# Moving evictions, taps and norm sums in a one-core vision tower: two of seven transposed tiles evicted by VectorE

## The diff under test

VectorE copies tiles 0 and 1 of seven from PSUM to `UC`, inside its loop of norm products, behind products 2 and 3, in the norms from layer 1's first half to layer 4's first half. They count on a semaphore of their own, `uc_dve`. ScalarE copies tiles 2 to 6. The transposes stand behind direct products 2 to 5 as 2, 2, 2 and 1. All 28 taps of the next step stand behind direct product 6. The three rounds of filler matmuls behind the token states are gone. The two sums of the statistics' even and odd halves are `tensor_reduce` over one strided operand, where they were `tensor_tensor` of two. The reciprocal root starts with one instruction, where it had two.

```diff
-TURN = [0, 2, 2, 5, 6, 7, 7, 7]
-FEED = [0, 0, 0, 0, 0, 0, 15, LC]
-PROJECT = [0, 0, 0, 0, 0, 3, 5, 7]
-EVICT = [0, 0, 4, 7, 7, 7, 7, 7]
+TURN = [0, 0, 0, 2, 4, 6, 7, 7]
+FEED = [0, 0, 0, 0, 0, 0, 0, LC]
+PROJECT = [0, 0, 0, 0, 0, 0, 4, 7]
+EVICT = [2, 2, 2, 4, 7, 7, 7, 7]
+LAST_EVICT = [2, 2, 2, 4, 6, 7, 7, 7]
+DVE_UC = 2
 EARLY = 3
 GAP = [1, 1, 1, 1, 1, 1, 6]
-IDLE = [1, 1, 1, 1, 1, 2, 3]
+IDLE = [1, 1, 1, 1, 1, 2, 0]
...
+        def by_dve(r, h):
+
+            return 2 <= r and (r, h) <= (NL + 1, 0)
+
+        def sets_by_dve(r, h):
+
+            return min(max(2 * (r - 2) + h, 0), 2 * NL - 1)
+
+        def evicted(eng, r, h, k):
+
+            if by_dve(r, h) and k < DVE_UC:
+                eng.wait_ge(uc_dve, DVE_UC * sets_by_dve(r, h) + k + 1)
+            else:
+                eng.wait_ge(uc_ready, turned(r, h) + k + 1 - DVE_UC * (sets_by_dve(r, h) + (1 if by_dve(r, h) else 0)))
+
+        def all_evicted(eng, r, h):
+            evicted(eng, r, h, NT - 1)
+            if by_dve(r, h):
+                evicted(eng, r, h, DVE_UC - 1)
...
-                    if n >= 2:
-                        pe.wait_ge(uc_ready, n - 1)
+                    if k >= 2:
+                        evicted(pe, r, h, k - 2)
+                    elif n >= 2:
+                        pe.wait_ge(uc_ready, n - 1 - DVE_UC * sets_by_dve(r, h))
...
                     if p == 0:
-                        pe.wait_ge(uc_ready, turned(l + 1, h) + NT)
+                        all_evicted(pe, l + 1, h)
...
                     if s > 0:
-                        to_uc((s - 1) // 2 + 2, (s - 1) % 2, EVICT[k], EVICT[k + 1])
+                        evict = EVICT if s + 1 < STEPS else LAST_EVICT
+                        to_uc((s - 1) // 2 + 2, (s - 1) % 2, evict[k], evict[k + 1])
...
-                link(v_.tensor_scalar(t.bitcast(I32), v.bitcast(I32), 1, None, ALU.logical_shift_right))
-                link(v_.tensor_scalar(y.bitcast(I32), t.bitcast(I32), -1.0, float(0x5f3759df), ALU.mult, ALU.add))
+                link(v_.tensor_scalar(y.bitcast(I32), v.bitcast(I32), -0.5, float(0x5f3759df), ALU.mult, ALU.add))
...
-                v_.tensor_tensor(by_token(q, h, 0)[:, u], ST[:, h, u, 1], ST[:, h, u, 4], ALU.add).then_inc(summed, 1)
+                v_.tensor_reduce(by_token(q, h, 0)[:, u], ST[:, h, u, 1:5:3], AX.X, ALU.add).then_inc(summed, 1)
...
-                link(v_.tensor_tensor(tmp, ST[:, h, :, 2], ST[:, h, :, 5], ALU.add))
+                link(v_.tensor_reduce(tmp, ST[:, h, :, 2:6:3], AX.X, ALU.add))
...
                 for k in range(NT):
                     t = T[:, k, 8 * h:8 * h + 8, :]
                     v_.tensor_tensor(t, t, rstd[:, k], ALU.mult).then_inc(t_ready, 1)
+                    if by_dve(q + 1, h) and 0 <= k - 2 < DVE_UC:
+                        n = turned(q + 1, h) + k - 2
+                        dve.wait_ge(tp_mm, n + 1)
+                        to, psum = time_order(q + 1, h, k - 2, PS[:, 2 + n % 2, :])
+                        v_.tensor_copy(to, psum).then_inc(uc_dve, 1)
```

More of the change, by code:

```diff
@@ L219, in tower @@
         uc_ready = sem("uc_ready")
+        uc_dve = sem("uc_dve")
         toep = sem("toep")
@@ L685, in win_units @@
                     n = h * UNITS + NT + k
-                    pe.wait_ge(uc_ready, turned(0, h) + k + 1)
+                    evicted(pe, 0, h, k)
                     pe.wait_ge(tok_ev, n - 1)
@@ L765, in project @@
                 w = h * NT + k
-                pe.wait_ge(uc_ready, turned(5, h) + k + 1)
+                evicted(pe, 5, h, k)
                 if w == 1:
@@ L771, in project @@
                 if h == 1:
-                    pe.wait_ge(uc_ready, turned(5, h) + NT)
+                    all_evicted(pe, 5, h)
                 for g in range(HP):
@@ L857, in _ @@
             pe.wait_ge(mlp_in, 16 * 4)
-            pe.wait_ge(uc_ready, turned(6, 0) + NT)
+            all_evicted(pe, 6, 0)
             for q in range(4):
@@ L868, in _ @@
             transposes(6, 1)
-            pe.wait_ge(uc_ready, 7 * UNITS)
+            all_evicted(pe, 6, 1)
             pe.wait_ge(wr_set, 1)
```

## The program it belongs to

```python
h = L0_tok_ref(x, ...)                       # patches, 3 graph layers, linear
h = h + L0_attn_ref(_layernorm(h), ...)      # the mixer, below
h = h + L0_ffn_ref(_layernorm(h), ...)       # top-k tokens through an MLP

def _ssm_layer(h, A, B, C, D):
    Cbar = C.mean(0)
    def step(state, u):
        y = jnp.einsum('bnh,n->bh', state, Cbar) + u @ D.T
        new_state = jnp.einsum('nm,bmh->bnh', A, state) + (u @ B.T)[:, :, None]
        return (new_state, y)
    ...
    y = jax.nn.gelu(y, approximate=False) + h
    return _ln(y)                            # mean and variance over 64 channels

def _L0_attn_ref(x, ...):
    h = x @ Win.T + bin_
    for l in range(4):
        h = _ssm_layer(h, A[l], Bm[l], Cm[l], Dm[l])
    return _ln(h) @ Wout.T + bout
```

## The kernel as it stood

| | |
|---|---|
| median of 3 runs | 666.99 us (659.81 to 667.82) |
| the profiled execution's own time | 664.59 us |
| its span | 662.8 us |
| TensorE matmul busy | 552.6 us, 83% |
| VectorE busy | 451.5 us, 68% |
| ScalarE busy | 277.7 us, 42% |
| GpSimd busy | 164.9 us, 25% |
| mean granted clock of TensorE | 0.909 |
| share of the chain that ended last | PE 56%, DVE 26%, ACT 8%, issue 5% |

### One profiled run, no edit

How to read it: one execution, slowest core, us unless ns; L and a number is a source line. 1 busy time by engine, 2 the same in 40 slices (tenths; PEclk the granted TensorE clock), 3 DMA queues, 4 the chain that set the end, 5 groups by cost and what they waited for, 6 DMA issues and landing times.

```text
span 662.8 us, 12032 instructions
## 1 busy us (share of the span) xinstructions
PE 552.6 (83%) x4561; PEld 464.3 (70%) x4561; DVE 451.5 (68%) x1477; ACT 277.7 (42%) x763; POOL 164.9 (25%) x143
## 2 busy tenths in 40 slices
PE   2698986999987399799889889889838769998876
PEld 2465555999987287687878878878725557666766
DVE  2346563565659869639698788688699958047676
ACT  3443330222121331356866966866917324424330
POOL 6011104000000402213433533443316100601164
PEclk9989797999988599599899999899877879999898
DMA  8865003200000000000020030000000000000027
GB/s 188 180 161 148 4 1 74 41 2 1 1 0 1 0 1 2 0 2 2 1 57 2 2 56 2 1 17 2 0 0 1 0 1 1 1 0 1 1 46 150
DMA packets 35620, 19.14 MB, mean 29 GB/s; under 512 B 33736, under 2 KB 34056, under 8 KB 35560
## 3 DMA queue, kind: packets, MB, share of 16 engines
q1 hardware_dynamic: 34376, 17.87, 12.5%
q0 software_dynamic: 288, 0.27, 0.3%
q10 hardware_dynamic: 896, 0.20, 0.2%
HBM read 11.45 MB, written 3.21 MB: 22 GB/s over the span
## 4 chain that ended last, share of the span: by engine, by line
PE 56%; DVE 26%; ACT 8%; issue 5%; SPq 2%; DMA 2%; POOL 0%; DVEq 0%; ACTq 0%
PE PS L632 10%; PE PS L606 7%; PE PS L624 6%; PE PS L844 6%; DVE POS L1301 6%; PE PS L679 5%; PE PS L706 4%; ACT XTB L966 4%; ACT UC L922 3%; DVE BIG L1293 3%; PE PS L834 3%; PE PS L539 3%; PE PS L527 3%; DMA XS<-in_x 2%; PE PS L516 2%
## 5 line engine op out<-in xcount | busy, mean ns | idle before, releaser
L1301 DVE BATCH_NORM_STATS2 POS<-BIG 112x6 f32<-112x64 f32 x672 | 93.1, 211 | 35.6 <-POOL BIG L1129 34.6
L1129 POOL TENSOR_TENSOR BIG<-BIG,XTB 112x512 f32<-112x512 f32 x56 | 71.3, 1273 | 142.0 <-ACT XTB L966 142.0
L679 PE MATMUL PS<-IDENT,BIG 112*128 112x112 f32 x392 | 62.5, 306 | 46.5 <-DVE BIG L1345 31.9
L966 ACT ACTIVATE XTB<-PS,ZT 112x64 f32<-112x64 f32 x448 | 94.8, 373 | 5.8 <-PE PS L632 5.5
L922 ACT COPY UC<-PS 128x448 f32<-128x448 f32 x98 | 61.1, 681 | 68.2 <-PE PS L679 68.2
L679 PEld LDWEIGHTS PS<-IDENT,BIG 112*128 112x128 f32 x392 | 48.3, 166 | 57.5 <-DVE BIG L1345 41.7
L632 PE MATMUL PS<-SWD,UC 128*112 128x128 f32 x448 | 72.7, 298 | 0.2 <-ACT XTB L966 0.2
L632 PEld LDWEIGHTS PS<-SWD,UC 128*112 128x112 f32 x448 | 57.7, 188 | 7.5 <-issue 1.2
L911 ACT ACTIVATE UC<-XS,BIAS 128x784 f32<-128x784 f32 x24 | 22.6, 947 | 93.8 <-DVE XS L1266 93.8
L844 PE MATMUL PS<-R,XS 128*112 128x128 f32 x448 | 56.3, 288 | 3.4 <-DVE BIG L1453 3.4
L844 PEld LDWEIGHTS PS<-R,XS 128*112 128x112 f32 x448 | 54.8, 190 | 5.7 <-issue 4.9
(11 more groups left out here) (186 smaller groups left out, 859.0 us busy)
## 6 DMA issues: line engine op xcount, KB each, us to landing
XS<-in_x SPq DMA_DIRECT2D x16, 588.0 KB
XS<-R SPq DMA_DIRECT2D x8, 448.0 KB, 8.3
out<-BIG SPq DMA_DIRECT2D x14, 196.0 KB, 3.2
POS<-in_pos SPq DMA_DIRECT2D x1, 392.0 KB, 15.8
R<-in_L_ffn_w SPq DMA_DIRECT2D x4, 64.0 KB, 2.2
out<-BIG SPq DMA_DIRECT2D x2, 112.0 KB, 2.7
out<-BIG SPq DMA_DIRECT2D x2, 84.0 KB, 2.1
CM<-in_L_attn_Dm ACTq DMA_DIRECT2D x4, 32.0 KB, 9.2
```

Of the source, the lines that this page charges most:

```text
L679: last = nc.tensor.transpose(PS[:, b + n % 2, TT * g:TT * g + TT], T[:, k, 8 * h + 2 * g:8 * h + 2 * g + 2, :], IDENT[0:TT, 0:TT])
L966: ins = nc.scalar.activation(GEL[:, n % 2, CH * b:CH * b + CH], PS[0:TT, DIRECT_BANK[u], CH * b:CH * b + CH], ACT.Gelu, bias=ZT[:, s % 2, ...
L1129: g_.tensor_tensor(tv, tv, GEL[:, u % 2, :].rearrange("p (b c) -> p b c", b=8), ALU.add).then_inc(gel_used, 1)
L1301: ins = v_.bn_stats(ST[:, h, 8 * k + b, :], src[:, k, 8 * h + b, :])
```

## Expected

TensorE and ScalarE were taken to pace the steps in turns, VectorE to bound behind them. Some 2 us from steps, 5 from the sum, 1 from roots and 1 from stalls made about 9 us: 658 us, range 648 to 667.

## On the chip

The kernel now needs 2.9% less time.

The kernel took 646.37 us (median of 4 runs, 641.28 to 647.73) against 666.27 us for the kernel before (median of 4, with one run more than the table of the kernel before has; 659.81 to 667.82). The ratio is 0.9705, with a 95% interval of 0.962 to 0.979: faster by 3%.

A forecast was written before the change was run, and what follows sets the result against it.

The forecast's parts named there:

- the clock: Mixer's steps: without fillers and with TensorE idle between pairs, the granted clock might fall every step, 1.7 us in six further steps.
- the step's gain: Mixer's steps: two evictions leave ScalarE, so the taps begin slightly earlier; 0.3 us a step, some 2 us in seven steps.
- The norms behind the steps: Behind the steps, where VectorE bounds: the larger part of the gain, from the sum, shorter reciprocal roots and stalls elsewhere.
- the term of the sum: Norms behind the steps: reading one operand, the tiny sum stops waiting beside GpSimd's adds; 4.0 to 6.5 us, taken as 5.
- the roots: Norms, behind the steps: shorter reciprocal roots give about 1 us.
- stalls elsewhere: Stalls outside the named sums and roots: 1 us won, place not named further.
- The strongest case against: Clock falls in every step and the sum's wait moves to the next two-operand instruction: about 673 us; no separate chance given.
- near 10.0: Mixer's step: the taps, all behind the direct product, begin near 10.0 us, where they effectively began at 9.2 + 1.06.

## Review

### Why the prediction was wrong

The measured 646.4 us lies under the range of 648 to 667 us; 658 us was forecast. The kernel became 3% faster mainly by two things: VectorE's small sums no longer wait for GpSimd in the last norms (5.3 us of the 7.3 us that this stretch became shorter), and each of the mixer's six steps is 0.9 us shorter, because two of the seven evictions left ScalarE, whose program ends last before the taps (5.3 us). The step that failed in the prediction is the size of this second gain, taken as 0.3 us a step; and it had the clock the wrong way round. The profiled span fell by 17.1 us where 9 us were forecast. Of the 8.1 us between, the step's gain accounts for 3.3, the clock in the steps for 3.3 and in the last step for 1.1, the last norms for 0.3.

**The norms behind the steps: right in the term of the sum, by luck in the total.** The forecast took 5 us from the two-operand sum, 1 us from the roots and 1 us from stalls elsewhere. From VectorE's first add of the last norms to its first product of the next norm the time fell from 50.5 to 43.2 us, by 7.3 us. The fourteen sums alone went from 7.6 to 2.3 us, by 5.3. The instruction that fell away in each of the three roots of this stretch gave 0.7 us. Another 1.8 us is a wait that no term named and that was only moved out of the stretch: an instruction of the root stood for 1.99 us, where it takes 0.22, beside a GpSimd add of 2.07 us before, and the seven norm products, met by that add after the change, took 6.2 us in place of 4.3. With the sums and the root changed alone the stretch took 43.8 us; with them put back in the changed kernel, 50.1 us. The strongest case against had the sum's wait move to the next two-operand instruction; next to nothing of it did (that instruction's mean went from 703 to 731 ns, 0.4 us in all).

**The step's gain: right in its mechanism, 0.3 us where 0.9 us was measured.** This is the term of the sum that was mis-sized. A step went from 24.30 to 23.39 us. Counted from the copy of the states in both kernels, the taps began effectively at 9.46 + 1.06 = 10.52 us before and at 9.77 us after. The forecast had 10.26 and "near 10.0". It counted the first from the bound of a stretch, 0.23 us behind the copy. For the second it added 0.2, four gelu units of 1.7 us and five evictions of 0.54 us to 9.8 us, where they make 9.7; the units took 1.59 to 1.65 us, the last eviction had landed at 9.46 us, and the direct product beside it ended at 9.77 us. The two small errors ate 0.5 us of a difference of 0.75 us. It also left out that 28 taps in one piece take 5.59 us where 3.05 + 2.71 us were on the chain before. Over six steps this is 5.3 us in place of the 1.8 us that 0.3 us a step gives.

The runs show what the 0.9 us is made of. The order of the transposes as 2, 2, 2 and 1, made alone, lengthened a step by 1.0 us, to 25.3 us. With the taps also behind the last direct product, which fills TensorE's wait for ScalarE's last eviction, the step was 24.29 us, and with the taps split again in the changed kernel 24.47 us, 1.08 us more than with them in one piece. The two evictions moved to VectorE took it from 24.29 to 23.39 us. The fillers and the sums did not move it (23.4 us with either put back). So without VectorE's copies the new order wins nothing. What VectorE's copies win in the old order no run shows, so whether the new order is needed for the gain stays open.

**The clock: the wrong way round.** The forecast saw one step of 26.0 us with the clock not whole and feared that it would spread, once the fillers were gone. In the profile before two of six steps were so, at a mean granted clock of 0.93 (2.4 GHz, and 1.2 GHz for about 3 us) and 1.67 us longer each; in the profile after, none: 3.3 us. The last step up to the last norms took 12.06 us at a mean of 0.86 before and 10.98 us at 1.00 after; with only the sums changed it took 11.01 us at 1.00, so this 1.1 us goes with the clock and needs no new order. The fillers do not show as a cause: with them put back no step was long.

Whether the order of the transposes is the cause is not shown. For it speaks the count: of the 12 profiled steps in the old order five had a mean granted clock of 0.93, one of them with its clock low from its start; of the 36 in the new order, over six kernels, one had, also low from its start, and it was 24.30 us long where its neighbours were 24.28 to 24.29. Against it speaks the last step: with the new order and ScalarE evicting all seven tiles it took 13.01 us in one kernel and 12.84 us in another, at 0.87. Each count is of one execution of a kernel, and the time ahead of the second copy of the states, in which the program was nearly the same, went from 306 to 320 us with its mean clock at 0.91 to 0.88. What TensorE did before the clock fell, in the long step from 413.0 us: it waited 1.38 us in one piece for the first evictions and 0.28 us soon after, and from 419 us its granted clock was 0.50. In a step of the changed kernel the waits are 0.23, 0.59 and 0.62 us, with work between them. But steps of the old order with the same two waits kept the whole clock, and so did the last step of the kernel with only the sums changed, behind a wait of 1.48 us. So the cause of the falls stays open.

The Trainium skill, on its page "TensorE: Matmul & The Clock Gate" (section "A second HAM failure mode: psum-queue depth-cycling"), tells of frequent short idles between groups of matmuls that make the clock gate swing. The fall at 419 us came behind two such idles, of 1.38 and 0.28 us, which agrees with it in kind; that they made the clock fall no run here shows.

**Terms left out.** The time ahead of the second copy of the states became 0.9 us shorter and the stretch to the end 0.9 us longer. Neither is shown to come from the change: over the profiled kernels the first went from 306.2 to 319.7 us and the second, in six of them, from 136.9 to 138.2. The parts add up: 5.3 + 3.3 + 7.3 + 1.1 + 0.9 - 0.9 = 17.0 us. The medians differ by 19.9 us; their runs spread over 6 to 8 us in each kernel, and the 3 us above the profiled spans are not placed.

### What to carry to other kernels

Where two engines hand buffers to and fro, write down for each engine the whole program from one common event to the point that the next stage waits for, and count both versions from that same event: a difference of 0.7 us is lost in two roundings, and it comes again in every step. Move work off the engine whose program ends last before the hand-over, even to an engine that is busier over the whole span, if that one has slack in this stage; then place an independent product in the wait that is left. Measure the parts together and singly: the order of the transposes alone made each step of this kernel 1.0 us longer, and with the taps in one piece and two evictions moved the step is 0.9 us shorter than before. And before a shorter stretch is put down to a change, compare its granted clock: 4.4 of the 17.1 us went with a clock that fell in one profile and not in the other.

### What the runs showed of the hardware

A VectorE `tensor_tensor` of 112 x 8 elements with both operands in SBUF took 0.16 us by itself and 1.23 us beside GpSimd's adds over two SBUF tiles; a `tensor_reduce` over one strided operand, which does the same sum, took 160 to 184 ns in all 84 cases, those beside the same adds among them. The Trainium skill states this on its page "SBUF — State Buffer", section "Who interferes with whom": a VectorE instruction with two SBUF inputs contends with a GpSimd instruction that reads SBUF, and one with at most one such input, outside the 2-port perf modes, does not, `tensor_reduce` named among those that never contend on this chip. The trace agrees with both halves.

A VectorE copy of 128 x 448 elements from PSUM took 624 ns in the median, ScalarE's of the same tile 0.53 to 0.54 us in a step's chain of waits, so the moved work became dearer by 0.08 us a tile and still paid.

The granted clock can fall for about 3 us in a stage whose step, at the whole clock, has TensorE busy for 22.2 of 24.3 us: it did in two steps of six that are issued alike, and not in the other four.
